# First layer's self-attention in another slot order: projection first, squares before maxima, mixed values turned before keys

### What does this kernel compute?

```python
q = (x @ Wq + bq).reshape(B, T, N_HEAD, hd).transpose(0, 2, 1, 3)
k = (x @ Wk + bk).reshape(B, T, N_GROUPS, hd).transpose(0, 2, 1, 3)
v = (x @ Wv + bv).reshape(B, T, N_GROUPS, hd).transpose(0, 2, 1, 3)
k = jnp.repeat(k, KV_PER_HEAD, axis=1)
v = jnp.repeat(v, KV_PER_HEAD, axis=1)
q_hat = q / (jnp.linalg.norm(q, axis=-1, keepdims=True) + EPS)
k_hat = k / (jnp.linalg.norm(k, axis=-1, keepdims=True) + EPS)
q_r = apply_rope(q_hat * factor, cos, sin)
k_r = apply_rope(k_hat, cos, sin)
scores = jnp.einsum('bhtd,bhsd->bhts', q_r, k_r) / math.sqrt(hd)
scores = jnp.where(causal[None, None], scores, -jnp.inf)
attn = jax.nn.softmax(scores, axis=-1)
y = jnp.einsum('bhts,bhsd->bhtd', attn, v)
return y.transpose(0, 2, 1, 3).reshape(B, T, C) @ Wo + bo
# then: x = layernorm(x + attention(x)), and the other five blocks
```

### What was edited?

The order of the steps within a slot changes on three engines; GpSimd's and SyncE's orders, and every instruction itself, stay. On TensorE and ScalarE the projection of tile s and its evictions open the slot. On VectorE the sums of squares of tile s stand ahead of the softmax of tile s-2. On TensorE the mixed values of tile s-4 are turned ahead of the queries and keys of tile s-1, and on ScalarE their eviction stands ahead of that of the queries and keys.

```diff
@@ ScalarE
                 for s in range(SLOTS):
+                    if live(s):
+                        if s == 0:
+                            act.wait_ge(vbd_set, 8)
+                        projected(s)
                     if live(s - 3):
                         weights_out(s - 3)
                     if live(s - 6):
                         turned_out(s - 6)
-                    if live(s):
-                        if s == 0:
-                            act.wait_ge(vbd_set, 8)
-                        projected(s)
+                    if live(s - 4):
+                        y_turned_out(s - 4)
                     if s == 2:
                         act.wait_ge(bo_full, 1)
                         act.activation(bo_all[:], o_ps, ACT.Copy).then_inc(bo_out, 1)
...
                         queries_keys(s - 1)
-                    if live(s - 4):
-                        y_turned_out(s - 4)
                     if live(s - 2):
                         exps(s - 2)
@@ VectorE
                         rotate(s - 1)
                     if live(s - 5):
                         sums(s - 5)
+                    if live(s):
+                        squares(s)
                     if live(s - 2):
                         softmax(s - 2)
-                    if live(s):
-                        squares(s)
                     if live(s - 3):
                         quotient(s - 3)
@@ TensorE
                 for s in range(SLOTS):
+                    if live(s):
+                        project(s)
                     if live(s - 3):
                         weights(s - 3)
                     if live(s - 2):
                         scores(s - 2)
                     if live(s - 6):
                         turn_back(s - 6)
-                    if live(s):
-                        project(s)
                     if s == 1:
...
+                    if live(s - 4):
+                        turn_y(s - 4)
                     if live(s - 1):
                         turn_queries_keys(s - 1)
-                    if live(s - 4):
-                        turn_y(s - 4)
                     if live(s - 3):
                         mix(s - 3)
```

### What does the profiler show before the change?

How to read it: one execution, slowest core, us unless ns; L and a number is a source line. 1 busy time by engine, 2 the same in 40 slices (tenths; PEclk the granted TensorE clock), 3 DMA queues, 4 the chain that set the end, 5 groups by cost and what they waited for, 6 DMA issues and landing times. The chain is left out here.

```text
span 1347.9 us, 21122 instructions
## 1 busy us (share of the span) xinstructions
PE 1156.9 (86%) x7532; PEld 684.5 (51%) x7532; DVE 789.7 (59%) x1524; ACT 588.0 (44%) x1221; POOL 444.7 (33%) x689
## 2 busy tenths in 40 slices
PE   5788875998898579999776888869999799999997
PEld 2455553454454235677322444557777433545454
DVE  2677769788888231333626665663655544555555
ACT  1455540667767521333345544526666242222120
POOL 5677845154543326233311342341111100000001
PEclk9899995899999979999868998999999999999999
DMA  6446415466564212332413000000000000000000
GB/s 200 131 133 221 139 54 129 108 151 147 138 149 110 53 36 91 102 107 91 137 60 133 1 1 0 1 1 2 2 2 2 24 1 0 4 12 5 12 5 28
DMA packets 72143, 91.65 MB, mean 68 GB/s; under 512 B 12360, under 2 KB 61152, under 8 KB 71232
## 3 DMA queue, kind: packets, MB, share of 16 engines
q1 hardware_dynamic: 67622, 80.65, 21.4%
q0 software_dynamic: 3408, 9.34, 1.9%
q10 hardware_dynamic: 1010, 0.31, 0.1%
HBM read 55.37 MB, written 29.17 MB: 63 GB/s over the span
## 5 line engine op out<-in xcount | busy, mean ns | idle before, releaser
L812 DVE TENSOR_REDUCE b_nm<-b_s 128x4 f32<-128x1024 f32 x128 | 150.7, 1209 | 31.5 <-PE b_s L903 31.4
L859 ACT ACTIVATE b_pr<-b_s 128x512 f32<-128x512 f32 x256 | 142.8, 602 | 58.5 <-PE b_s L922 58.5
L922 PE MATMUL b_s<-b_qs,b_ks 75*128 75x256 bf16 x512 | 90.9, 282 | 25.0 <-ACT b_pr L859 20.8
L903 PE MATMUL b_s<-b_ks,b_qs 72*128 72x256 bf16 x512 | 86.4, 297 | 16.0 <-DMA b_qs<-qparts 12.2
L2375 POOL TENSOR_SCALAR f_rstd<-f_mv 128x1 f32<-128x1 f32 x16 | 3.8, 240 | 268.0 <-DVE f_mv L2514 267.9
L2459 DVE TENSOR_TENSOR f_prod<-f_sg,f_kept 128x512 f32<-128x512 f32 (+1 forms) x48 | 33.2, 692 | 98.0 <-ACT f_kept L2404 95.1
L1735 DVE SCALAR_TENSOR_TENSOR d_acc<-d_pad,d_cw,d_acc 128x512 f32<-128x512 f32 x72 | 60.2, 841 | 50.6 <-ACT d_acc L1660 48.9
L1848 PE MATMUL dps_ip<-residT,d_win 128*128 128x512 f32 x160 | 82.4, 652 | 4.5 <-ACT d_acc L1660 3.2
L2584 PE MATMUL fps_h<-residT,w_f_w 128*128 128x512 f32 x176 | 83.9, 617 | 2.4 <-DVE f_inner L2496 2.4
L903 PEld LDWEIGHTS b_s<-b_ks,b_qs 72*128 72x128 bf16 x512 | 46.6, 103 | 53.4 <-issue 20.7
L922 PEld LDWEIGHTS b_s<-b_qs,b_ks 75*128 75x128 bf16 x512 | 40.4, 100 | 63.1 <-ACT b_pr L859 57.6
(11 more groups left out here) (400 smaller groups left out, 2715.3 us busy)
## 6 DMA issues: line engine op xcount, KB each, us to landing
kparts<-a_cparts SPq DMA_DIRECT2D x48, 192.0 KB, 2.6
b_ks<-kparts SPq DMA_DIRECT2D x32, 288.0 KB
b_qs<-qparts SPq DMA_DIRECT2D x96, 96.0 KB
b_nd<-b_os SPq DMA_DIRECT2D x64, 128.0 KB, 3.0
xrows<-in_c_fill SPq DMA_DIRECT2D x13, 387.0 KB, 4.4
c_xrow<-xrows SPq DMA_DIRECT2D x39, 129.0 KB
c_back<-routed SPq DMA_DIRECT2D x16, 256.0 KB, 3.3
qparts<-b_xp SPq DMA_DIRECT2D x48, 64.0 KB, 2.6
```

Of the source, the lines that this page charges most:

```text
L812: dve.tensor_reduce(nm[s % 2][:, 4 * n:4 * n + 4].rearrange("p (g h) -> p g h", h=2), s1[step % 2][:], AX.X, ALU.max, negate=True).then_in ...
L859: act.activation(pr[g % 8][:], s2[g % 2][:], ACT.Exp, scale=SCALE).then_inc(s2_out, 1)
L903: ins = pe.matmul(s1[step % 2][:, g % 2, qh, :], qs[s % 3][0:ROWS, g, qh * P:(qh + 1) * P], ks[s % 3][0:ROWS, g, :], start=True, stop=True)
L922: ins = pe.matmul(s2[g % 2][:, lh, :], ks[x % 3][0:ROWS + 3, g, lh * P:(lh + 1) * P], qs[x % 3][0:ROWS + 3, g, :], start=True, stop=True)
```

### What were the times without the change?

| | before |
|---|---|
| median of three runs (lowest to highest) | 1352.55 us (1351.14 to 1353.16) |
| profiled execution, its own time | 1349.73 us |
| its span | 1347.9 us |
| TensorE busy | 1156.9 us (86%) |
| VectorE busy | 789.7 us (59%) |
| ScalarE busy | 588.0 us (44%) |
| GpSimd busy | 444.7 us (33%) |

### What was expected?

The prediction took a ring of waits between VectorE and GpSimd to bound the first stage's slots at 10.33 us; 8.95 us each saves 1.38 us over 15 slots, 21 us, giving 1332 us, range 1323 to 1343 us.

### Faster or slower?

The kernel now needs 2.3% less time.

| | before | after |
|---|---|---|
| median | 1352.84 us (1351.14 to 1353.16, 4 runs) | 1321.22 us (1319.30 to 1322.62, 4 runs) |
| ratio, with its 95% interval | | 0.9768 (0.9751 to 0.9785) |
| profiled execution, its own time | 1349.73 us | 1321.81 us |
| its span | 1347.9 us | 1320.0 us |

The medians differ by 31.6 us, the two profiled executions by 27.9 us: that of before lies 3.1 us under its median. What follows reads the 27.9 us; where the other 3.7 us lie can't be read from traces.

What follows compares the result with a forecast made beforehand.

Steps and rivals of the forecast that it cites:

- The first stage sets the gain, and it reaches the end whole.: First stage, ending near 200 us: later stages follow in blocks of their own, so its gain of 21 us arrives whole.
- A ring of VectorE and GpSimd set the slot, and placing the squares ahead of the softmax opens it.: First stage's slots: early squares give GpSimd work 2.4 us earlier; without waits VectorE needs 8.2 us, GpSimd 8.7 us.
- the projection's place as a help: First stage, TensorE and ScalarE: projection first brings the squares' input early enough, scores still before the softmax; no separate size.
- TensorE's wait of 1.6 us goes when the turned values go first.: First stage: TensorE's eviction wait, 12.8 us in eight slots, disappears with values turned and evicted first, leaving slots of 8.7 us.
- A slot of 8.95 us.: First stage's slot after the change: engines at 8.2 to 8.7 us interlock imperfectly, so 8.95 us, 1.38 us less.
- The small wait that was allowed for in front of the keys' turn: TensorE in first stage's slots: the keys' turn may wait some 0.2 us for an eviction the projection used to cover.
- The filling slots gain less than the others.: First stage's pipeline fill: claimed to gain less than other slots, though 1.38 us was counted over all 15 slots.
- The 10.33 us of the prediction: First stage's slot before the change, from 16 runs of GpSimd's power between 18.3 and 173.3 us: 155.0/15.

### Why the prediction had the direction right and the size wrong

The slots of the first stage are counted by the norm's power on GpSimd, which runs once in each: four slots in which the pipeline fills (second to sixth power) and ten steady ones (to the sixteenth). A ring is a closed chain of steps on several engines, each of which waits for the one before, from a step in one slot to the same step in the next; a slot can't be shorter than it.

The main cause of the gain: the early projection and the early squares together open two rings of nearly equal length (9.93 us and 10.1 to 10.6 us), and the early turned values then take away the wait that TensorE is left with. The whole change takes 31.6 us off the median (1352.84 to 1321.22 us, ratio 0.9768). Without the projection's part the kernel took 1350.22 us against 1351.92 before it in the same session, without the squares' part 1350.58 us, both within the uncertainty of no change; with projection and squares but the turned values left in place it took 1334.78 us. The squares alone gave 1351.62 us.

- *The first stage sets the gain, and it reaches the end whole.* Held, but for 0.5 us: the next stage begins 28.4 us earlier in the trace and the span is 27.9 us shorter.
- *A ring of VectorE and GpSimd set the slot, and placing the squares ahead of the softmax opens it.* Half right. That ring was there, 10.1 to 10.6 us long, and it stayed where the squares stayed. But a second one was as long: in its old place the projection ends each slot's chain on TensorE, so early squares wait for its eviction (14.1 us in eight slots with the squares moved alone) and hold up the softmax, the exponentials, the weights and the scores ahead of the next projection, 9.93 us around. The prediction named the projection's place as a help that brings the squares' input early enough; the runs show it to be a condition for any gain from the squares.
- *TensorE's wait of 1.6 us goes when the turned values go first.* Held, but only with the rings open: with them open it is worth 1334.8 - 1321.2 = 13.6 us (two sessions, whose medians of the kernel before differ by 0.9 us; in the traces the ten steady slots fell from 99.2 to 87.3 us), of which some 3 us may belong to the half clock of two slots, 11.5 us against 9.87; with the projection still late TensorE waits 1.60 us for the exponentials instead.
- *A slot of 8.95 us.* Nearly: the ten steady slots took 8.73 us. They fell by 1.59 us each where 1.38 were counted, 15.9 us for 13.8. The small wait that was allowed for in front of the keys' turn did not show after the change, as the turned values stand between it and the eviction (with projection and squares alone, where they do not, the keys' turn waited 0.56 us); another of 0.43 us, for the sum that frees the values' buffer, took its place and fits within the 8.73.
- *The filling slots gain less than the others.* This is the step that failed. The sum took 1.38 us off each of 15 slots, 20.7 us in all: 13.8 for the ten steady slots, 5.5 for the four filling ones, 1.4 for the one ahead of them. They gave 15.9, 12.4 and 0.0 us. The filling slots fell from 44.4 to 32.0 us, 3.1 us each, twice what a steady slot gained. The 10.33 us of the prediction was a mean over one slot of 7.5 us, four of 11.1 and ten of 10.3 us. With the 27.9 us of the two traces alone the time would be 1324.9 us, inside the predicted range; the 3.7 us more between the medians have no place in a trace, so that part of the miss stays open.

Why the filling slots were the slowest is in the timeline of the kernel before, in a slot that the prediction did not read:

```profile
45.75 1.22 DVE L444 TENSOR_TENSOR a_sm<-a_s,a_mx 128x1024 f32<-128x1024 f32 x1
...
46.33 0.73 PE L530 MATMUL a_qkv<-a_wqkv,residT 128*64 128x64 f32 x16
...
48.62 1.56 ACT L409 ACTIVATE a_kbd<-a_tr,headmask 128x256 f32<-128x256 f32 x4
...
50.05 1.08 ACT L399 ACTIVATE a_pr<-a_sm 128x1024 f32<-128x1024 f32 x1
...
51.18 1.97 PE L557 MATMUL a_pt<-ident,a_pr 128*128 128x128 f32 x8 [2.48 <-ACT a_pr L399]
...
52.94 1.06 PE L541 MATMUL a_s<-a_causal,identb 128*128 128x512 bf16 x2
...
53.93 1.27 PE L546 MATMUL a_s<-a_kbd,a_qT 64*64 64x256 f32 x16
...
55.13 1.34 PE L525 MATMUL a_qkv<-a_wqkv,residT 128*128 128x320 f32 x4
...
57.13 0.73 PE L530 MATMUL a_qkv<-a_wqkv,residT 128*64 128x64 f32 x16
...
57.90 0.44 ACT L376 ACTIVATE a_sq<-a_qkv 128x320 f32<-128x320 f32 x1 [3.69 <-PE a_qkv L530]
...
58.37 0.49 DVE L450 TENSOR_REDUCE a_ss<-a_sq 128x20 f32<-128x320 f32 x1 [0.59 <-ACT a_sq L376]
...
58.94 3.56 POOL L320 TENSOR_TENSOR a_nrm<-a_ss,phalf 128x20 f32<-128x20 f32 x1 [3.07 <-DVE a_ss L450]
```

The projection stands last in a chain that begins with a wait for the exponentials (2.48 us), and GpSimd waits 3.07 us for its squares. The exponentials (L399) are late although their input is ready at 46.97 us: on ScalarE they stand behind the evictions of the projection and of the turned keys (L409). So projection, evictions, exponentials, weights, scores and the next projection (46.33 to 57.13 us) close a third ring, of 10.8 us. The same stretch after the change, with the projection first (between the starts of the fourth and the fifth power), has no wait ahead of the weights, and the squares are evicted while the weights turn:

```profile
43.66 0.73 PE L531 MATMUL a_qkv<-a_wqkv,residT 128*64 128x64 f32 x16
44.33 1.09 PE L558 MATMUL a_pt<-ident,a_pr 128*128 128x128 f32 x8
44.43 0.44 ACT L377 ACTIVATE a_sq<-a_qkv 128x320 f32<-128x320 f32 x1 [0.60 <-PE a_qkv L531]
...
47.06 0.47 DVE L451 TENSOR_REDUCE a_ss<-a_sq 128x20 f32<-128x320 f32 x1
...
48.77 3.56 POOL L321 TENSOR_TENSOR a_nrm<-a_ss,phalf 128x20 f32<-128x20 f32 x1
```

GpSimd does not wait for the squares any more: their sum is done at 47.53 us, 1.2 us before it takes them up. With projection and squares alone the four filling slots took 31.7 us, so these two parts carry all of it. Neither does so without the other: the filling slots took 44.8 us with the squares alone and 41.4 us with projection and turned values.

Part of this may be TensorE's clock, granted at 0.50 from 51 to 53 us in the kernel before. In the slot shown the weights, the mask and the scores took 1.97, 1.06 and 1.27 us, and 1.09, 0.59 and 1.11 us after the change: 1.5 us of the 2.9 that the slot gained (10.81 to 7.91 us). No run separates the clock from the order.

The Trainium skill states in "PSUM — Partial Sum Buffer", section "Engine vs sequencer instructions", that the queues of ScalarE, VectorE and GpSimd are strictly first in, first out, and that matmuls start in program order. The trace agrees for VectorE: with the squares moved alone, a slot's scores were done at 117.17 us, but their maxima began at 120.92, behind the squares at 120.52, which had waited for their eviction.

### What carries over to other kernels?

Where several engines run the steps of a software pipeline in a fixed order, a wait that the trace names need not be the limit: before costing its removal, walk the ring that the new order closes (from the moved step to its own producer in the next slot) and sum that too; here it was 9.93 us against 10.3, and moving one step gained nothing. Parts of such a reordering are not to be valued one by one: squares and turned values gave 0.1%, projection and turned values 0.2%, projection and squares 1.1%, all three 2.3%. And read the filling slots by themselves, since a mean over all slots hides that they wait on another ring; here they gained 3.1 us each, the steady ones 1.6.

### What did the runs show of the hardware?

TensorE's granted clock fell in the kernel before after some of its 1.6 us waits, not after all of them. Windows of the kernel before (length, busy time of PE, PEld, DVE, ACT and POOL, TensorE's granted clock, DMA share, GB/s): a slot's wait for the turned values, the work behind it, and the work behind the same wait of the next slot.

```profile
120.30:123.00 2.70, 1.14 (x33) 1.01 (x32) 2.63 (x7) 2.65 (x10) 0.83 (x2) 1.00 1.29 352
123.00:126.20 3.20, 3.16 (x30) 2.25 (x30) 1.01 (x5) 1.95 (x2) 3.05 (x3) 1.00 0.92 373
...
132.80:136.20 3.40, 3.36 (x12) 2.90 (x13) 1.75 (x6) 0.93 (x1) 3.36 (x1) 0.51 0.87 219
```

At 0.51, which is the 1.2 GHz level, the four output matmuls took 2.07 us instead of 1.13 and the eight turns of the weights 1.80 instead of 1.07. TensorE's steady slots of the kernel before are 9.80 us, or 11.3 and 11.4 where this happens, twice in ten (at 92 and 133 us), so up to 1.5 + 1.6 = 3.1 of the 15.9 us of the steady slots may belong to the clock; no run separates this. It may be less, as the ring of VectorE and GpSimd was 10.1 to 10.6 us by itself. After the change the clock stayed at 1.00 from 31 to 145 us. The Trainium skill, "TensorE: Matmul & The Clock Gate", section "What's actually happening", states that the clock has these two levels and depends on how busy TensorE has been. The trace agrees so far as 0.51 stands behind a wait and 1.00 after the change, where the waits of 1.6 us are gone; but the same wait of 1.59 us a slot earlier left the clock at 1.00.
